# Weighted sums and values issued by turns to four groups of 32 partitions, and the zeroing of the tiles' rows placed after the expert weights' loads

### What is the reference?

```python
def _local_window_attn(Q, K, V):            # 16 heads of 8, windows of 32 positions
    sc = jnp.einsum('bhnid,bhnjd->bhnij', Qb, Kw) / np.sqrt(D)     # each window sees 64 keys
    p = jax.nn.softmax(jnp.where(mask, sc, -jnp.inf), axis=-1)
    return jnp.einsum('bhnij,bhnjd->bhnid', p, Vw)

def step(state, t):                          # _L1_attn_ref: one position after the other
    inp_t, gate_t, u_t = t
    s = jnp.tanh(state @ A.T + u_t)
    s = gate_t * s + (1.0 - gate_t) * inp_t
    return (s, s)

for e in range(8):                           # _L1_ffn_ref: top 2 of 8 experts
    h = jax.nn.silu(xt @ W1[e] + b1[e]) * (xt @ W2[e] + b2[e])
    y = y + (h @ W3[e] + b3[e]) * cw[:, e:e + 1]
```

### Which lines change?

Three things. The values of a unit were 8 products of 64 keys by 64 columns, each to 64 rows of PSUM; now they are 16 products of 32 keys each, and successive ones go to a different 32 rows. The weighted sums were two bursts of 16 products, each burst taking turns between two groups of 32 rows; now one burst of 32 products at `k` 26 takes turns among all four, and nothing stands at `k` 21. The zeroing begins at `G` -36 and not -60, which on SyncE's queue is behind the load and the stores of the last array.

```diff
                     for b in (0, 1) if k == 12 else (2, 3):
-                        for o in range(2):
-                            last = e.matmul(b3[KW * o:KW * o + KW, 64 * b:64 * b + 64], xnT(u)[:, WIN * b:WIN * b + KW],
+                        for half, o in ((0, 0), (1, 0), (0, 1), (1, 1)):
+                            at, keys = KW * o + WIN * half, WIN * (b + half)
+                            last = e.matmul(b3[at:at + WIN, 64 * b:64 * b + 64], xnT(u)[:, keys:keys + WIN],
                                             m.wv[:, :].rearrange("p (r g c) -> p g r c", r=2, g=2)[:, o], start=True, stop=True)
...
-                elif k == 21:
-                    e.wait_ge(s_ptd, u + 1)
-                    e.wait_ge(s_vx, u + 1)
-                    e.wait_ge(s_ql, min(u + 2, NU))
-                    weighted(u, 0)
                 elif k == 25:
                     e.wait_ge(s_pt, u + 1)
                     e.wait_ge(s_spread, 4 * j + 4)
+                    e.wait_ge(s_ptd, u + 1)
+                    e.wait_ge(s_ql, min(u + 2, NU))
...
                 elif k == 26:
                     e.wait_ge(s_pta, u + 1)
-                    weighted(u, 1).then_inc(s_pv, 1)
+                    e.wait_ge(s_vx, u + 1)
+                    weighted(u).then_inc(s_pv, 1)
...
-            def weighted(u, n):
+            def weighted(u):
 
                 for r in range(2):
                     for h in range(HH):
-                        for i in range(2):
-                            b, at = 2 * n + i, 18 * (HH * r + h)
-                            last = e.matmul(b4[WIN * b:WIN * b + WIN, at:at + 18], PT[:, n, 2 * i + r, WIN * h:WIN * h + WIN],
+                        for b in range(NB):
+                            at = 18 * (HH * r + h)
+                            last = e.matmul(b4[WIN * b:WIN * b + WIN, at:at + 18], PT[:, b // 2, 2 * (b % 2) + r, WIN * h:WIN * h + WIN],
                                             vx[:, 8 * b + 4 * r + h, :, :].rearrange("p g c -> p (g c)"), start=True, stop=True)
...
-                if (G + 60) % 100 == 0 and 0 <= (G + 60) // 100 < 2 * len(BATCHES):
-                    zero((G + 60) // 100)
+                if (G + 36) % 100 == 0 and 0 <= (G + 36) // 100 < 2 * len(BATCHES):
+                    zero((G + 36) // 100)
```

### What does the profiler show before the change?

How to read it: one execution, slowest core, us unless ns; L and a number is a source line. 1 busy time by engine, 2 the same in 40 slices (tenths; PEclk the granted TensorE clock), 3 DMA queues, 4 the chain that set the end, 5 groups by cost and what they waited for, 6 DMA issues and landing times. The chain is left out here.

```text
span 1879.9 us, 47281 instructions
## 1 busy us (share of the span) xinstructions
PE 1626.4 (87%) x17284; PEld 1253.7 (67%) x17284; DVE 1117.0 (59%) x3756; ACT 939.1 (50%) x3010; POOL 848.8 (45%) x1143
## 2 busy tenths in 40 slices
PE   1899399999999999899999999998988887999970
PEld 0565277777677777677767777766776676887870
DVE  5566256656757656665675666654554565776762
ACT  0455155544554554554555455443544465776660
POOL 3445043433644643463464355345215137634646
PEclk9999699998998998989899899985988999999995
DMA  5324999930000000000000000004334356886852
GB/s 123 98 83 155 320 349 348 348 113 2 24 2 2 18 7 2 9 17 2 2 24 2 2 14 12 2 8 134 99 111 151 102 170 218 279 263 202 274 182 67
DMA packets 172917, 203.93 MB, mean 108 GB/s; under 512 B 13216, under 2 KB 155632, under 8 KB 172688
## 3 DMA queue, kind: packets, MB, share of 16 engines
q1 hardware_dynamic: 148368, 115.92, 19.5%
q0 software_dynamic: 20432, 83.99, 14.1%
q10 hardware_dynamic: 3888, 1.00, 0.3%
HBM read 98.21 MB, written 102.66 MB: 107 GB/s over the span
## 5 line engine op out<-in xcount | busy, mean ns | idle before, releaser
L1057 ACT ACTIVATE psum<-psum 128x8 f32<-128x8 f32 x1024 | 167.0, 163 | 601.1 <-PE psum L813 591.5
L1451 DVE TENSOR_TENSOR work<-psum,work 128x8 f32<-128x8 f32 x1024 | 175.6, 171 | 470.5 <-ACT psum L1057 457.3
L813 PEld LDWEIGHTS psum<-work,w5T 128*128 128x128 f32 x2048 | 332.4, 201 | 160.4 <-DVE work L1451 134.7
L601 PE MATMUL psum<-work,identh 128*128 128x512 f16 x1086 | 420.7, 393 | 1.4 <-POOL work L1125 1.4
L813 PE MATMUL psum<-work,w5T 128*128 128x8 f32 x2048 | 377.8, 257 | 48.7 <-DVE work L1451 40.1
L1167 POOL TENSOR_TENSOR work<-work 128x512 f32<-128x512 f32 x128 | 135.0, 1055 | 150.7 <-DVE work L1353 150.6
L871 PE MATMUL psum<-work 128*128 128x256 f16 x680 | 190.9, 281 | 10.6 <-issue 8.2
L1588 DVE SCALAR_TENSOR_TENSOR work<-psum,work 128x256 f32<-128x256 f32 x340 | 152.0, 479 | 70.1 <-PE psum L873 64.0
L872 PE MATMUL psum<-work 128*128 128x256 f16 x680 | 191.3, 281 | 0.0
L873 PE MATMUL psum<-work 128*128 128x256 f16 x680 | 190.8, 281 | 0.0
L601 PEld LDWEIGHTS psum<-work,identh 128*128 128x128 f16 x1086 | 183.4, 169 | 10.5 <-issue 1.6
(11 more groups left out here) (288 smaller groups left out, 3792.8 us busy)
## 6 DMA issues: line engine op xcount, KB each, us to landing
xs<-work SPq DMA_DIRECT2D x2, 13184.0 KB, 41.6
ys<-work SPq DMA_DIRECT2D x2, 13184.0 KB, 77.4
work<-xs SPq DMA_DIRECT2D x85, 128.0 KB
ys<-work SPq DMA_DIRECT2D x85, 128.0 KB
xs<-work SPq DMA_DIRECT2D x1, 9088.0 KB, 67.7
ys<-work SPq DMA_DIRECT2D x1, 9088.0 KB, 70.5
work<-in_W SPq DMA_DIRECT2D x24, 256.0 KB, 2.9
wd<-work SPq DMA_DIRECT2D x48, 128.0 KB, 1.9
```

Of the source, the lines that this page charges most:

```text
L601: e.matmul(b7, m.identh[:, :], zeros.bitcast(F16)[:, 0:N5], start=True, stop=True)
L813: e.matmul(U[:, B * s:B * s + B], AT, R[:, :, past:past + 1].rearrange("p b o -> p (b o)"), start=False, stop=True, skip_group_check=True) ...
L1057: e.activation(u, u, ACT.Tanh).then_inc(s_th, 1)
L1451: e.tensor_tensor(R[:, :, s:s + 1].rearrange("p b o -> p (b o)"), U[:, B * s:B * s + B], g[:, :, s:s + 1].rearrange("p b o -> p (b o)"), A ...
```

### How long did it take before?

| | us |
|---|---|
| median of three runs (lowest, highest) | 1886.14 (1870.89, 1891.13) |
| the profiled execution | 1881.62 |
| its span | 1879.9 |

### Did it help?

The edit saved 3.3% of the run time.

| | before | after |
|---|---|---|
| median, us (lowest, highest) | 1878.52 (1870.84, 1891.13), four runs | 1813.67 (1809.08, 1820.33), four runs |
| span of the profiled execution, us | 1879.9 | 1812.7 |
| first recurrence tanh, us | 265.7 | 229.3 |
| the 1023 periods of the recurrence, us | 1221.8 | 1188.4 |
| from the last tanh to the end, us | 392.3 | 395.1 |

The ratio is 0.9665, with a 95% interval of 0.9625 to 0.9705: 64.9 us less by the medians. The last three rows are read from the start of each of the 1024 tanh instructions of the recurrence, and say where the 67.2 us between the two spans lie: 36.4 ahead of the recurrence, 33.5 in it, and 2.8 given back behind it.

What follows compares the result with a forecast made beforehand. It took the kernel as bound by one stall before a step-by-step recurrence, in which TensorE is nearly full. 1886 - 31 - 3 - 9 = 1843 us, shaded to 1845, range 1824 to 1863.

Steps and rivals of the forecast that it cites:

- The stall: Before the recurrence: with the zeroing behind the last load, about 31 us go, plus about 3 us of clock.
- The pace: Weighted sums over four groups: one instruction per 9 ns for 16.6, so 64 take about 0.76 us for 1.41.
- The rival of the forecast: Four-way order keeps 16.6 ns (13 us more), doubled values cost 31 us more: about 1896 us; no separate chance given.
- What a unit saves: Recurrence: 0.3 us saved per unit, up to 0.2 back in the longer burst; about 9 us over 64 units.
- The values: Value products in the recurrence: 8 instructions at 30 ns become 16 at about half that, no gain.
- The base: Time of the whole kernel before the change, from which the savings were subtracted: 1886 us in the sum.

Runs made afterwards that it cites:

- the attention's part alone: The changed kernel with the zeroing back at G -60, so only values and weighted sums differ from the kernel before: 1843.56 us beside 1882.88, ratio 0.9798.

### Why was the prediction wrong in size?

**Main cause of the outcome.** Two things of nearly the same size, each measured alone. The expert weights' last load no longer stands behind 13 MB of zeroing: with this part alone the kernel took 1835.88 us for 1882.88, and the recurrence began 33.5 us earlier. And the 16 weighted sums of the first burst left a step in which TensorE had other products to do, so that their whole 0.69 us were saved there: with the attention's part alone the kernel took 1843.56 us for 1882.88. In the changed kernel the steps at the old place of that burst fell from 93.5 to 60.1 us over 50 units, while the steps with the other burst, now with twice as many instructions, rose only from 73.6 to 74.6. The two do not add up in full: 47.0 and 39.3 us alone, 64.9 together.

**The stall: right.** The forecast said that TensorE's 31 us without work would go, with about 3 us of lowered clock: 34 us. Measured: 36.4 us up to the first recurrence step with the whole change, 33.5 with the zeroing moved alone, and there nothing of it was taken back later (392.3 and 392.4 us behind the last tanh). One reading under it was off: the 35.16 us are not the load's own time but the time that its issue stood on SyncE's queue. From issue to landing it took 41.5 us, for 2.9 in the median of the 24 loads. In the kernel before:

```profile
L1632 SPq DMA_DIRECT2D work<-in_W x1: 35157/35157/35157, 174.9 to 174.9; - x1
DMA to landing us min/median/max: 41.5/41.5/41.5
```

The Trainium skill, page DMA: Bandwidth & Descriptors, section Queues, rings and completion order, says that on each DMA engine the descriptors of a queue are consumed in ring order. The trace agrees: the zeroing transfer was issued at 174.21 us and landed at 215.61, the load at 174.90 and 216.42.

**The pace: right.** It was inferred from the gate products, which already went over four groups, that 64 instructions would take 0.76 us; they took 48.2/64 = 0.75 us. With the same 64 in pairs of groups they took 1.12 us. The rival of the forecast, that the old pace of 16.6 ns stays, is refuted by this: the pace over four groups is (0.75 - 0.188)/63 = 9.0 ns. The Trainium skill, page TensorE: Matmul & The Clock Gate, section The mechanism (Part 3), says that matmuls on different tiles of the array run side by side, about 4 ns from start to start. This trace agrees on the overlap and shows 9.0 ns, with a weight load for every product.

**What a unit saves: mis-sized, and the step that failed.** The forecast took 0.3 us for the removed burst and 0.2 us for the longer one, 9 us in all. It got the 0.3 from one example: a step of 1.17 us with a burst, next to one of 0.88 without. That step held the *second* burst, at `k` 26, and it was short even for its kind, whose median was 1.40 us. The step of 0.88 beside it holds other work and is near the shortest there are (0.85 us in the median of several kinds), so the difference showed no more than how far that one step could shrink. The first burst, at `k` 21, stood in a much longer step. In the kernel before, the timeline of 560 to 625 us has one:

```profile
577.73 0.64 PE L797 MATMUL psum<-work,w5T 128*128 128x128 f32 x2
578.18 0.35 PE L728 MATMUL psum<-ident,work 128*128 128x128 f32 x1
578.45 0.69 PE L743 MATMUL psum<-work 128*32 128x18 f32 x32
579.07 0.39 PE L813 MATMUL psum<-work,w5T 128*128 128x8 f32 x2
```

The drive of the next block and another unit's transpose are ahead of the burst, and the recurrence's product has to wait for all of it. The median of such steps was 1.82 us; it became 1.13. The mean went from 1.87 to 1.20, that is 0.67 us for a burst of 0.69, not 0.3. The other half of the term was wrong the same way: the longer burst cost 0.02 us a step and not 0.2, since it grew by only 0.05 us. 50 units by (0.67 - 0.02) are 32 us where the sum had 9 for all 64. In each case that was measured a burst in the recurrence cost about its own length: 0.69 us removed gave 0.67, the 0.36 us more of the pairs cost 0.35, and a burst of 0.45 us put into the next step cost 0.49 there.

**The values: a sign missed.** The forecast called 16 instructions at half the pace "no gain", put the term at nothing and left it there. In busy time that was right: 0.44 us a place for 0.48. But with the values put back as 8 products of 64 keys, and all else changed, the kernel took 1804.18 us, 9.5 less than the whole change. The 512 added products (1,024 matmul instructions and as many weight loads) brought two pauses of 2.90 and 2.79 us in TensorE while the zeroing filled the DMA engines, each with a clock at half afterwards; the first 128 steps took 142.0 us with them and 132.5 without. That the pauses are late instruction loads is inferred, but from much: they wait for nothing in the profile, they stand exactly 1,280 instructions apart, which is five instruction transfers of 16 KiB (256 instructions each, by 148 transfers for 37,852 instructions), and each holds one such transfer, from 271.11 to 272.04 us and from 326.14 to 327.02. Pauses of 2.52 to 2.90 us in three more kernels with the added products stand at the same places, each with such a transfer inside. The Trainium skill, page Runtime: NRT & Kernel Launch, section Instruction fetch mechanics, says that a sequencer fetches its instructions in blocks by a DMA queue of its own and that this is mostly hidden. In the recurrence behind the zeroing the trace agrees, with no pause of this kind over 0.8 us; under 350 GB/s it was not hidden twice. No run took the DMA load away with the added products kept, and none kept their number but moved the places where a transfer begins, so which of these makes a transfer late stays open.

**The base.** The sum started from 1886.14 us, the median of three; the four runs compared with the change had 1878.52. That hid 7.6 us of the gap, and it goes with the clock: executions of the very same kernel before ran from 1864.92 us at a mean granted clock of 0.946 to 1891.3 at 0.926. The 31.3 us between 1845 and the measured 1813.67 add up so: 24.5 us from the recurrence (33.5 for 9), 2.4 from the start, 2 by which the sum of 1843 had been raised, less the 2.8 given back at the end; and of the base 7.6 less 2.3, since the two profiled executions differ by 67.2 us and the medians by 64.9.

**What stays open.** With the zeroing moved alone, the recurrence was 11.9 us shorter though no product in it was cheaper, and the clock was at its lower level for 41.0 us in steps 128 to 767 in place of 81.9. In the whole change that was 23.9 us, with 3.9 us lost again after step 800, where the low clock lasted longer. Whether the change brings the better clock about, or the profiled executions happened to differ as those of the kernel before do among themselves, these runs don't settle. It bears on the sum of the two parts more than on the whole change: there the medians of the 16 kinds of step fell by 0.69 us a round, 34.5 of the 37.3 us in the first 800 steps.

### What carries over to other kernels?

What a burst costs is read from the step that holds it, and not from the difference to a neighbouring step, which holds other work: here that difference gave 0.3 us for a burst that cost 0.67, its full length. Sort the steps by what stands in them (here by their place in a round of 16) and take the median of each kind before putting a price on a move. Independent small products to 32 rows of PSUM should go by turns over all four groups and in one burst: here 0.75 us for 1.12 in pairs and 1.41 in two bursts of pairs. A queue that runs ahead of the program's place markers puts a bulk transfer in front of whatever load is issued next, so bulk writes go behind the last load that an engine waits for; and products that save no time are not free while such writes run, as their instructions have to be loaded too (9.5 us here for 512 products, by pauses of which the late load is inferred).

### What did the runs show of the hardware?

- Four groups of 32 output rows by turns: 9.0 ns an fp32 instruction of 32 weight columns and 18 moving columns, each with its weight load, against 14.8 to 16.6 ns over two groups.
- The same 64 instructions in two bursts instead of one cost 0.18 us more of step time (129.0 us for 120.1 over 50 units), of which 0.15 is busy time (0.90 us for 0.75); the wait of 0.23 us that the profile shows in the median before a burst's first weight load did not come on top.
- TensorE stood still for 2.90 and 2.79 us, without a wait, while a bulk write ran at 350 GB/s, after 5,569 and 6,849 of its instructions, five 16 KiB instruction transfers apart and each with one such transfer inside; the two pauses came at the same instructions in the kernel with the attention's part alone (301.7 and 357.3 us). The clock fell from its upper to its lower level (2.4 to 1.2 GHz) 1.9 and 1.2 us after the pauses began and stayed there for 6.8 us each. In the kernel with two bursts over four groups it fell for 3.4 us after a pause of 2.63 us and not at all after one of 2.52.
- The same program varied by 26 us with the mean granted clock, from 1864.92 us at 0.946 to 1891.3 at 0.926.
